# Context attention: how the row maxima reach the query stack

**Trace summary.** How to read it: one execution, slowest core, us unless ns; L and a number is a source line. 1 busy time by engine, 2 the same in 40 slices (tenths; PEclk the granted TensorE clock), 3 DMA queues, 4 the chain that set the end, 5 groups by cost and what they waited for, 6 DMA issues and landing times. The chain is left out here.

```text
span 1484.1 us, 44674 instructions
## 1 busy us (share of the span) xinstructions
PE 1237.4 (83%) x17559; PEld 871.4 (59%) x17559; DVE 982.4 (66%) x2342; ACT 803.6 (54%) x1318; POOL 511.1 (34%) x544
## 2 busy tenths in 40 slices
PE   5983799999999999999998489988977977662795
PEld 2761256666666666666666457766764644451795
DVE  3871788888888888888881366666763533337796
ACT  1552267778787777777776432233452754452122
POOL 3315766666666666666610210002210000002000
PEclk9995589999999999999998689998986988875798
DMA  4003333333333333333310200008302999912300
GB/s 118 2 0 90 118 115 116 116 117 106 101 104 96 116 116 116 115 113 96 113 39 3 87 0 1 0 0 248 92 0 65 264 239 254 243 42 105 88 2 26
DMA packets 61592, 140.35 MB, mean 95 GB/s; under 512 B 24816, under 2 KB 34400, under 8 KB 60544
## 3 DMA queue, kind: packets, MB, share of 16 engines
q1 hardware_dynamic: 61440, 138.11, 31.5%
HBM read 92.65 MB, written 0.95 MB: 63 GB/s over the span
## 5 line engine op out<-in xcount | busy, mean ns | idle before, releaser
L942 DVE TENSOR_REDUCE c_thirds<-c_ring 112x1 f32<-112x500 f32 x768 | 484.4, 673 | 110.6 <-PE c_ring L816 107.8
L1029 ACT ACTIVATE c_P<-c_psE 125x896 f32<-125x896 f32 x384 | 349.8, 919 | 121.5 <-PE c_psE L859 119.5
L859 PE MATMUL c_psE<-c_Qst,c_Kst 64*125 64x112 f16 x3072 | 169.2, 230 | 17.0 <-ACT c_P L1029 9.1
L871 PE MATMUL c_psO<-c_P,c_V 125*32 125x168 f32 x3072 | 169.7, 314 | 0.0
L816 PE MATMUL c_ring<-c_Kst,c_Qst 64*112 64x500 f16 x768 | 158.7, 391 | 7.7 <-DVE c_q_lo L920 4.8
L763 POOL TENSOR_TENSOR c_k_hi<-c_keys_f,c_one 128x500 f16<-128x500 f32 x96 | 97.9, 1020 | 190.7 <-ACT c_keys_f L1008 166.0
L859 PEld LDWEIGHTS c_psE<-c_Qst,c_Kst 64*125 64x125 f16 x3072 | 119.0, 134 | 75.4 <-ACT c_P L1029 46.1
L734 POOL TENSOR_TENSOR c_ctx_lo<-c_ctx_f,c_ctx_hi 128x500 f16<-128x500 f32 x96 | 109.1, 1136 | 7.5
L766 POOL TENSOR_TENSOR c_k_lo<-c_keys_f,c_k_hi 128x500 f16<-128x500 f32 x96 | 108.8, 1133 | 7.5
L874 PE MATMUL c_psO<-c_P,c_V 125*32 125x56 f32 x3072 | 108.8, 214 | 0.0
L874 PEld LDWEIGHTS c_psO<-c_P,c_V 125*32 125x32 f32 x3072 | 100.5, 111 | 10.4
(11 more groups left out here) (316 smaller groups left out, 2491.8 us busy)
## 6 DMA issues: line engine op xcount, KB each, us to landing
c_ctx_f<-in_ctxT SPq DMA_DIRECT2D x32, 750.0 KB
c_Kst<-c_k_hi SPq DMA_DIRECT2D x64, 375.0 KB
c_ctxT<-in_ctxT SPq DMA_DIRECT2D x32, 750.0 KB, 25.3
c_rows<-in_ctx SPq DMA_DIRECT2D x32, 672.0 KB
c_Kst<-c_k_lo SPq DMA_DIRECT2D x32, 375.0 KB
c_Qst<-c_q_hi SPq DMA_DIRECT2D x64, 56.0 KB
m_spread<-m_flat SPq DMA_DIRECT2D x8, 392.0 KB, 7.4
c_mask<-in_mask SPq DMA_DIRECT2D x32, 82.0 KB
```

The costliest lines, as they stand in the source:

```text
L859: mm = nc.tensor.matmul(psE[0:CHUNK, units.slot(h, unit), half, PT * g:PT * (g + 1)], Kst[u][rows, g, CHUNK * c:CHUNK * (c + 1)], Qst[u][r ...
L871: nc.tensor.matmul(psO[R * g:R * g + R, 0:3, 0:S], V3[:, h, c, g, :], P[:, c % P_SLOTS, g, 0:3 * S], start=(c == 0), stop=(c == CHUNKS - 1 ...
L942: nc.vector.tensor_reduce(thirds[:, tile, third:third + 1], ring[k % Units.RING][0:PT, 0:THIRD], AX.X, ALU.max).then_inc(max_read, 1)
L1029: nc.scalar.activation(P[:, c % P_SLOTS, :, :].rearrange("p g (a n) -> p a g n", a=2), psE[0:CHUNK, units.slot(u % 2, ("exp", c)), :, 0:2 ...
```

**Starting point.**

| what | us |
|---|---|
| time, median of 3 (lowest to highest) | 1483.48 (1483.36 to 1488.61) |
| time of the profiled execution | 1485.93 |
| its span in the profile | 1484.1 |
| TensorE matmuls busy | 1237.4 (83% of the span) |
| VectorE busy | 982.4 (66%) |
| ScalarE busy | 803.6 (54%) |
| GpSimd busy | 511.1 (34%) |

**Reference program.**

```python
B, S, D, SK, H, DK = 32, 56, 128, 1500, 16, 8
qh = einsum('bsd,hdk->bhsk', q, W_q)
kh = einsum('bsd,hdk->bhsk', k, W_k)
vh = einsum('bsd,hdk->bhsk', v, W_v)
scores = einsum('bhqk,bhsk->bhqs', qh, kh) * inv_sqrt_dk
attn = softmax(scores, axis=-1)            # over the 1500 context rows
ctx = einsum('bhqs,bhsk->bhqk', attn, vh)
return ctx @ W_o.T + b_o
```

**Patch.** The shift no longer runs on TensorE and ScalarE. VectorE turns `top` (now 128x32, zero outside the 8 columns of maxima) in 32x32 blocks into `turned`, and SP copies the rows of `turned` into rows 0 and 64 of `Qst` by four transfers; the sign is carried by -1 in `Kst`. The unit "shift" leaves the order of `psE`'s slots. `Qst`, `q_hi` and `q_lo` hold two heads per row instead of four, since a row's other two were zero.

```diff
-    PLAN = {0: [("K", 0)], 2: [("K", 1)], 4: [("K", 2), ("shift", 0)], 6: [("V", 0)],
+    PLAN = {0: [("K", 0)], 2: [("K", 1)], 4: [("K", 2)], 6: [("V", 0)],
...
-        q_hi, q_lo = sb("c0_q_hi", [128, B, HG, S], F16), sb("c0_q_lo", [128, B, HG, S], F16)
+        q_hi, q_lo = sb("c0_q_hi", [128, B, 2, S], F16), sb("c0_q_lo", [128, B, 2, S], F16)
...
-        Qst = [sb(f"c0_Qst{v}", [128, GROUPS, HG, S], F16) for v in range(SLOTS)]
+        Qst = [sb(f"c0_Qst{v}", [128, GROUPS, 2, S], F16) for v in range(SLOTS)]
...
# SP, in step s: after the den transfers, before stack_keys()
+                if has(s, -1, B - 1):
+                    sp.wait_ge(turned_made, s + 2)
+                    wait_pos(sp, e_ready, CHUNKS * s)
+                    rows = Qst[(u + 1) % SLOTS][0:128:64, :, :, :].rearrange("h g j q -> h g (j q)")
+                    for row in range(0, PT, 32):
+                        end = min(row + 32, PT)
+                        sp.dma_start(rows[:, :, row:end], turned[row:row + 8, 0:end - row]).then_inc(shift_made[h], 16)
...
# TensorE
-            def shift(s, u, i, k):
-                h, unit = u % 2, ("shift", k)
-                pe.wait_ge(top_made, s + 2)
-                if s == -1:
-                    pe.wait_ge(ident_made, 1)
-                units.wait_free(pe, s, h, i, unit)
-                for half in range(2):
-                    for g in range(GROUPS):
-                        mm = nc.tensor.matmul(psE[:, units.slot(h, unit), half, PT * g:PT * (g + 1)],
-                                              top[:, 2 * g + half:2 * g + half + 1].to_broadcast([PT, 128]),
-                                              ident_f16[0:PT, 0:PT], start=True, stop=True)
-                mm.then_inc(ready["shift"], 1)
...
                 if c == 0:
-                    units.wait_read(pe, s - 1, i, ("shift", 0))
+                    pe.wait_ge(shift_made[1 - h], 64 * (s // 2 + 1))
...
-                                              Qst[u][rows, g, 2 * half:2 * half + 2, :], start=True, stop=True)
+                                              Qst[u][rows, g, :, :], start=True, stop=True)
...
# VectorE, the end of step s; and in queries()
-                    wait_pos(dve, ready["shift"], s + 2)
-                    nc.vector.tensor_reduce(top[:], thirds[:], AX.X, ALU.max).then_inc(top_made, 1)
+                    nc.vector.tensor_reduce(top[0:PT, 0:8], thirds[:], AX.X, ALU.max).then_inc(top_made, 1)
+                    dve.wait_ge(top_made, s + 3)
+                    if has(s, -1, B - 2):
+                        dve.wait_ge(shift_made[h], 32 * (s + 2 + h))
+                    nc.vector.transpose(turned[:], top[:]).then_inc(turned_made, 1)
...
-                    for j in range(HG):
+                    for j in range(2):
                         nc.vector.scalar_tensor_tensor(q_lo[:, 8 * k:8 * k + 8, j, :], src, own_head[:, j:j + 1],
...
# ScalarE
-            def move_shift(s, u, i, k):
-                h, unit = u % 2, ("shift", k)
-                units.wait_ready(act, s, i, unit)
-                for half in range(2):
-                    row = slice(64 * half, 64 * half + 1)
-                    moved = nc.scalar.activation(Qst[(u + 1) % SLOTS][row, :, 2 * half:2 * half + 2, :],
-                                                 psE[row, units.slot(h, unit), half, 0:BLK].rearrange(
-                                                     "p (g j s) -> p g j s", g=GROUPS, j=2), ACT.Copy, scale=-1.0)
-                moved.then_inc(read["shift"], 1)
```

More of the change, by code:

```diff
@@ L541 @@
     SLOTS = 2
-    PER_STEP = {"exp": CHUNKS, "V": 3, "K": 3, "shift": 1, "den": 1, "y": 1}
-    PLAN = {0: [("K", 0)], 2: [("K", 1)], 4: [("K", 2), ("shift", 0)], 6: [("V", 0)],
+    PER_STEP = {"exp": CHUNKS, "V": 3, "K": 3, "den": 1, "y": 1}
+    PLAN = {0: [("K", 0)], 2: [("K", 1)], 4: [("K", 2)], 6: [("V", 0)],
             8: [("V", 1)], 9: [("den", 0)], 10: [("V", 2)], 11: [("y", 0)]}
@@ L555, in has @@
     def has(kind, s):
-        low, high = {"exp": (0, B), "V": (-1, B - 1), "K": (-3, B - 3), "max": (-2, B - 2), "shift": (-1, B - 1),
+        low, high = {"exp": (0, B), "V": (-1, B - 1), "K": (-3, B - 3), "max": (-2, B - 2),
                      "den": (2, B + 1), "y": (2, B + 1)}[kind]
@@ L564, in count @@
     def count(self, kind, k, s, i):
-        turn = {"exp": s, "V": s + 1, "K": s + 3, "shift": s + 1, "den": i - 1, "y": i - 1}[kind]
+        turn = {"exp": s, "V": s + 1, "K": s + 3, "den": i - 1, "y": i - 1}[kind]
         return self.PER_STEP[kind] * turn + k + 1
@@ L612, in context_attention @@
         wq, wk, wv, bo, wo, sum_row = (core.small[f"c0_{n}"] for n in ("wq", "wk", "wv", "bo", "wo", "sum_row"))
-        own_head = sb("c0_own_head", [128, HG])
+        own_head = sb("c0_own_head", [128, 2])
         wq_rows = sb("c0_wq_rows", [128, 128])
-        q_hi, q_lo = sb("c0_q_hi", [128, B, HG, S], F16), sb("c0_q_lo", [128, B, HG, S], F16)
+        q_hi, q_lo = sb("c0_q_hi", [128, B, 2, S], F16), sb("c0_q_lo", [128, B, 2, S], F16)
         ctx_f32 = sb("c0_ctx_f32", [128, SK])
@@ L623, in context_attention @@
         Kst = [sb(f"c0_Kst{v}", [128, GROUPS, SK], F16) for v in range(SLOTS)]
-        Qst = [sb(f"c0_Qst{v}", [128, GROUPS, HG, S], F16) for v in range(SLOTS)]
-        ones, zeros = ctx_lo[0:R, SLOTS - 1, :], sb("c0_zeros", [R, GROUPS, HG, S], F16)
+        Qst = [sb(f"c0_Qst{v}", [128, GROUPS, 2, S], F16) for v in range(SLOTS)]
+        ones, zeros = ctx_lo[0:R, SLOTS - 1, :], sb("c0_zeros", [R, GROUPS, 2, S], F16)
         V3 = sb("c0_V3", [CHUNK, 2, CHUNKS, GROUPS, R])
@@ L630, in context_attention @@
         thirds = sb("c0_thirds", [PT, 8, 3])
-        top = sb("c0_top", [PT, 8], F16)
-        ident_f16 = sb("c0_ident_f16", [128, 128], F16)
+        top = sb("c0_top", [128, 32], F16)
+        turned = sb("c0_turned", [128, 32], F16)
         sums = sb("c0_sums", [128, HG, 2, S])
@@ L648, in context_attention @@
         den_gathered, rden_made, rden_spread = (sem(f"c0_{n}") for n in ("den_gathered", "rden_made", "rden_spread"))
-        k_hi_made, k_split, top_made, ident_made = (sem(f"c0_{n}") for n in (
-            "k_hi_made", "k_split", "top_made", "ident_made"))
+        k_hi_made, k_split, top_made, turned_made = (sem(f"c0_{n}") for n in (
+            "k_hi_made", "k_split", "top_made", "turned_made"))
+        shift_made = [sem(f"c0_shift_made{v}") for v in range(2)]
         max_ready, max_read, av_done, o_moved = (sem(f"c0_{n}") for n in ("max_ready", "max_read", "av_done", "o_moved"))
@@ L704, in step @@
                     wait_pos(sp, e_ready, CHUNKS * s)
-                    sp.wait_ge(q_lo_made, HG if first else NBLK * HG)
+                    sp.wait_ge(q_lo_made, 2 if first else 2 * NBLK)
                     for part, half in enumerate((q_hi, q_lo, q_hi)):
@@ L721, in _ @@
         def _(pool):
-            fills = ((ones, 1.0), (zeros[:], 0.0), (own_head[:], 0.0),
-                     *((own_head[R * j:R * j + R, j:j + 1], 1.0) for j in range(HG)), (V3[:, :, :, :, 24:R], 0.0),
+            fills = ((ones, -1.0), (zeros[:], 0.0), (own_head[:], 0.0),
+                     *((own_head[R * j:R * j + R, j % 2:j % 2 + 1], 1.0) for j in range(HG)), (V3[:, :, :, :, 24:R], 0.0),
                      (one[:], 1.0), (V1[:, :, :, :, 8:R], 0.0), (V3[:, :, :, :, 24:25], 1.0), (V1[:, :, :, :, 24:25], 1.0))
@@ L780, in queries @@
                 for k in range(NBLK):
-                    wait_pos(pe, q_lo_made, HG * (k - 1))
+                    wait_pos(pe, q_lo_made, 2 * (k - 1))
                     nc.tensor.matmul(psE[:, 0, k % 2, 0:BLK], wq_rows[:], xT[:, k * BLK:(k + 1) * BLK],
                                      start=True, stop=True).then_inc(q_ready, 1)
-                pe.wait_ge(q_lo_made, NBLK * HG)
+                pe.wait_ge(q_lo_made, 2 * NBLK)
                 pe.wait_ge(bo_moved, 1)
@@ L816, in maxima @@
                 nc.tensor.matmul(ring[k % Units.RING][0:PT, 0:THIRD],
-                                 Qst[v][strips[half], g, 2 * half:2 * half + 2, :],
+                                 Qst[v][strips[half], g, :, :],
                                  Kst[v][strips[half], g, THIRD * third:THIRD * (third + 1)],
                                  start=True, stop=True).then_inc(max_ready, 1)
-            def shift(s, u, i, k):
-                h, unit = u % 2, ("shift", k)
-                pe.wait_ge(top_made, s + 2)
-                if s == -1:
-                    pe.wait_ge(ident_made, 1)
-                units.wait_free(pe, s, h, i, unit)
-                for half in range(2):
-                    for g in range(GROUPS):
-                        mm = nc.tensor.matmul(psE[:, units.slot(h, unit), half, PT * g:PT * (g + 1)],
-                                              top[:, 2 * g + half:2 * g + half + 1].to_broadcast([PT, 128]),
-                                              ident_f16[0:PT, 0:PT], start=True, stop=True)
-                mm.then_inc(ready["shift"], 1)
```

(21 more changed lines are left out.)

**Estimate beforehand.** The prediction took TensorE to set the pace in the steady steps. From 1483.5 us it subtracted 17 us for 32 shifts and 1.5 us for the halved query work, giving 1465 us, range 1456 to 1478 us.

**Effect.** The edit saved 1.1% of the run time.

The changed kernel took 1468.72 us (median of 4 executions, 1463.50 to 1475.13), the kernel before beside it 1484.76 us (median of 4): a ratio of 0.9891, 95% interval 0.9845 to 0.9937. The profiled execution took 1463.50 us, its span is 1461.6 us.

The account below looks back on a forecast made before the run.

Parts of the forecast that it names:

- 0.54 us as the price of the eight matmuls: In the turns with keys and shift, the eight shift matmuls on TensorE's path cost 0.54 us, 32 times: 17 us.
- ScalarE's copies cost nothing more: At the shift, ScalarE's two copies (1.08 us) lie beside TensorE's work and add nothing to its price.
- 1 to 2 us from the halved queries: At the stage's start half the query work goes, but first maxima wait for stacking transfers: 1 to 2 us gained.
- The key stacks, with about 1 us of slack: In even steps key stacks start 2.5 us later, end about 488.3, and still land before the next maxima.
- the worst case: Small transfers hold SP's queue 2 us each, key stacks land 5 us late, near 1510 us; slower by over 0.5%: 0.09.
- The transpose as off the path: VectorE's one small added transpose per step is off the path if transfers land in time.
- 17 us for 32: Over the stage, the shift is made 32 times at 0.54 us each, so removing it gains 17 us.

**Why the prediction came near, and where its reasons failed.**

The forecast was 1465 us in a range of 1456 to 1478 us; the kernel took 1468.72 us instead of 1484.76 us. That it came so near is in part luck: a step gained more than was counted, and the start and the end of the stage gave less.

**What sets the gain.** The main cause is that the shift no longer has a place in the order in which results of TensorE take the two slots of `psE`. While it had one, the scores of the turn behind it got the slot of the third keys unit and could not start before ScalarE had read the keys; without it they get the slot that exp left about 0.6 us earlier. The changed kernel's steady steps are 0.66 us shorter than before (even and odd steps take 20.18 and 17.75 us against 20.84 and 18.41 us). With nearly all of the shift's work cut from the kernel before, and only its place kept, the steps were 0.04 us shorter. With the shift's eight matmuls put back into the changed kernel, ahead of the keys and without a place of their own, they were 0.27 us longer than the changed kernel's. So some 0.4 us of the 0.66 us came with giving up the place although the matmuls stayed. Whether another place in the order would have been as cheap was not tried.

**The step that failed: 0.54 us as the price of the eight matmuls.** The prediction took the interval between scores in two turns with and without the shift, 3.55 and 3.01 us, and gave the difference to the matmuls, since they too take 0.56 us. The size was near, the reason not. Two things end at the same time in that turn of the kernel before: TensorE is done with the shift matmuls at 476.97 us, and ScalarE's read of the keys ends at 476.92 us. Six matmuls fewer alone gave 0.04 us a step, because the read remained; shorter copies on ScalarE alone gave 0.04 us. When two waits end within 0.05 us of each other, the row shows one of them only.

**"ScalarE's copies cost nothing more."** This held within 0.04 us a step. The gain is nevertheless larger than 0.54 us. The two turns with keys and shift fell from 3.55 to 2.93 us, which is 0.08 us less than the two turns with keys alone that the prediction compared them with; and the turn of the first values fell from 1.49 to 1.45 us, as exp ahead of it no longer comes behind the copies.

**1 to 2 us from the halved queries.** The mechanism that limits it was right, the size was too large. With the halved queries alone, put into the kernel before, the first maxima started 0.9 us earlier, the steady steps were unchanged, and the kernel took 1485.73 us, a ratio of 1.0009 (0.9982 to 1.0035). From the first layer norm to the first sums the changed kernel was 0.2 us shorter than before, and that stretch differs by up to 3 us between traces.

**The key stacks, with about 1 us of slack.** The prediction counted that the transfers that fill `Kst` for the next maxima would start 2.5 us later and the maxima half a microsecond earlier, and that the transfers would still land in time. They started 1.7 us later in the step and had 2.35 us less time until the maxima. The four issues ahead of them took 2.20 us, not the 8 us of the worst case. The slack was mostly enough: a matmul waited 0.84 us in one step of 28. With the shift's transfers issued ahead of the transfers of the softmax sums (den), that wait was gone and the time, 1468.06 us, was the same within its spread. The Trainium skill, "DMA: Bandwidth & Descriptors", section Queues, rings and completion order, says that each DMA engine takes the descriptors of a ring in order. No run here shows the order in a ring; the traces show the later issues and the bytes behind them.

**The transpose as off the path.** It is, in three of four steps. Where VectorE's loop turns, the transpose and the turn come together, and the step is about 0.4 us longer than its like; that happened five times, 2 us in all. No run took the transpose away, so this is read and not tested.

**What the sum left out: the end of the stage.** 28 steady steps gave 16.0 us, the forecast had 17 us for 32. Then the last three batches gave back 2.8 us. The last batch, without keys, values and maxima to make, took 20.97 us in the changed kernel and 13.26 us before; the batch ahead of it took 18.74 us and 22.95 us (19.32 us in the two kernels with the unit whose clock did not fall there). The rows by stretch show the clock of TensorE (the number behind the last bracket, as a share of full speed), first before, then after:

```profile
787.00:799.00 12.00, 10.89 (x176) 8.74 (x176) 0.25 (x1) 6.89 (x10) 0.00 (x0) 0.57 0.02 4
808.00:821.00 13.00, 8.84 (x273) 7.33 (x266) 0.39 (x1) 9.46 (x11) 0.00 (x0) 1.00 0.01 3
```

```profile
788.00:808.00 20.00, 14.96 (x256) 11.27 (x260) 0.06 (x1) 9.17 (x10) 0.00 (x0) 0.51 0.01 2
```

Before, the clock fell to its lower level (1.2 GHz) for about 10 us in the batch before the last, and was back at 2.4 GHz for the last. After, it fell as the last batch began and stayed low to its end; TensorE had shown 2.95 of 4 us as busy in the four microseconds ahead of that. In the five traces of kernels that keep the unit, the last batch took 13.26 or 13.27 us; in the three without it, 20.97, 19.74 and 18.52 us. Whether the change brings the lower clock about, and by what, stays open: no run was made for it.

About 1.1 us of the 7.7 us do not come from the clock, as ScalarE's exp shows, first before, then in the changed kernel with the matmuls put back, both at the upper clock:

```profile
810.40 0.92 ACT L1029 ACTIVATE c_P<-c_psE 125x896 f32<-125x896 f32 x1 [0.53 <-PE c_psE L859]
811.67 2.54 ACT L1029 ACTIVATE c_P<-c_psE 125x896 f32<-125x896 f32 x3 [0.35 <-PE c_psE L859]
814.73 0.92 ACT L1029 ACTIVATE c_P<-c_psE 125x896 f32<-125x896 f32 x1 [0.53 <-PE c_psE L859]
```

```profile
801.55 0.92 ACT L1029 ACTIVATE c_P<-c_psE 125x896 f32<-125x896 f32 x1 [0.53 <-PE c_psE L863]
...
804.27 0.92 ACT L1029 ACTIVATE c_P<-c_psE 125x896 f32<-125x896 f32 x1 [0.53 <-PE c_psE L863]
```

With no keys or values between them, two neighbouring turns get the same slot of `psE`, and such a pair takes 804.27 - 801.55 = 2.72 us. The shift's place, though empty in this batch, kept the fifth and the sixth turn on different slots: three exps follow each other at once, and four turns take 814.73 - 810.40 = 4.33 us instead of 2 x 2.72 = 5.44 us. Giving up the place costs this once. The rest goes with the clock: at the lower level a pair takes 3.93 us (789.70 to 793.63 us in the changed kernel).

**The range of one execution.** Of the 22.6 us between the profiled executions only 13.3 us are in the changed stage. The rest fell in later stages with the same code, which took 631.8 to 644.3 us in the other traces.

**What to carry to other kernels.**

Where results share slots in a fixed order, a short unit costs by the slot that it hands to the next one: look at which read frees the slot of the unit behind it, before adding up the time of its own instructions, and look too at the last steps, where the other units of the order are missing. When two releases end at nearly the same time, cut each alone and then both; if that does not help, look at the order. Judge a gain of 1% by the intervals of repeated steps in the trace, nearly all of which agreed within some 0.05 us here, and not by one span, which moved by 9 us in code that nobody had touched.

**What the runs showed that I had not expected.**

- A unit with two matmuls (0.26 us) and two copies of 8 elements (0.33 us) held a place in the order that cost nearly as much as the full shift: 39.16 us for two steps against 39.25 us.
- Later stages with the same code differed by 12.5 us between traces (631.8 to 644.3 us), and 30 executions of one kernel lay between 1470.87 and 1491.25 us.
- The last batch of the stage ran its 20 us at the lower clock, at 0.51 of full speed, in the changed kernel, and at full clock before. The batch took 7.7 us longer, of which about 1.1 us lies in the order of the slots: a place that stays empty in that batch still decides which turns share a slot.
- The transpose of 128x32 16-bit elements on VectorE took 0.21 us, with 0.13 us of wait ahead of it.
